# Causal attention rebuilt: scores from two-part float32r, two heads in the halves of the array, masks by matmul, maxima and exponentials over two banks

### What does this kernel compute?

```python
x = x + 0.5 * ffn(layernorm(x), ...)          # base matmul plus adapters of 8 groups
def attn(x, Wq, bq, Wk, bk, Wv, bv, Wo, bo):  # on layernorm(x)
    q = (x @ Wq.T + bq).reshape(b, l, 32, 16).transpose(0, 2, 1, 3)
    k, v = ...                                # the same with Wk, bk and Wv, bv
    scores = jnp.einsum('bhqd,bhkd->bhqk', q, k) / math.sqrt(16)
    scores = jnp.where(jnp.tril(jnp.ones((l, l), bool)), scores, -jnp.inf)
    out = jnp.einsum('bhqk,bhkd->bhqd', jax.nn.softmax(scores, axis=-1), v)
    return out.transpose(0, 2, 1, 3).reshape(b, l, 512) @ Wo.T + bo
x = x + attn(layernorm(x), ...)
x = x + 0.5 * ffn(layernorm(x), ...)
```

### Which lines change?

- q and k are kept as two float32r parts in place of three bf16 parts, and three products of parts are summed instead of six: 48 rows of contraction in place of 96 (50 with the two rows of the maximum, in place of 98).
- Two heads of a pair stand in rows 0 to 63 and 64 to 127 of one tile, so each matmul of scores uses half the rows of the array, and the two heads' matmuls stand one after the other in the program, into two PSUM banks.
- The mask of the maxima is added by four small bf16 matmuls for each pair and diagonal tile. VectorE then takes all maxima by plain reductions over two banks, two heads at a time: 20 a unit in place of 48.
- The exponentials are 20 instructions a unit in place of 24.
- PSUM: maxima and exponentials take turns in three places of two banks; one bank for the values and one for transposes. TensorE's list in a unit is now 20 cycles: maxima scores, exponential scores, and behind six of the cycles the values of two steps at once. The last two steps of a unit's values are made in the next unit.
- ScalarE takes over the first part of the negated maximum. In stage A the cutting of q and k falls from five instructions to two for each tile. The load of the output weights and of stage C's first rows is issued behind the last unit's other work.

```diff
 UNITS = BATCH * NG
 VC = HD + 1
-PARTS = 3
-
-TERMS = [(0, 0), (0, 1), (0, 2), (1, 0), (1, 1), (2, 0)]
+PARTS = 2
+
+PAIRS = HG // 2
+
+TERMS = [(0, 0), (0, 1), (1, 0)]
 KROWS = HD * len(TERMS)
 SROWS = KROWS + 2
+HALF = P // 2
 NPACK = 3
-LOADS = 3 * len(TERMS) + 1
+LOADS = 2 * 2 * len(TERMS) + 1
 QT = SEQ // P
 STEPS = [(c, kt) for c in range(2) for kt in range(CT * (c + 1))]
 NS = len(STEPS)
 DIAG = [s for s, (c, kt) in enumerate(STEPS) if kt >= CT * c]
-PBUF = 3
...
-    return (sb("q", [SROWS, 2, HG, CH], BF16), sb("k", [SROWS, HG, SEQ], BF16), sb("v", [P, QT, HG * VC], F32))
+    return (sb("q", [P, 2, PAIRS, CH], F32R), sb("k", [P, PAIRS, SEQ], F32R), sb("v", [P, QT, HG * VC], F32))
...
     for n, (q_part, k_part) in enumerate(TERMS):
-        at = slice(n * HD, (n + 1) * HD)
-        for c in range(2):
-            src = q_scr[q_part, bass.ds(u * rows, rows), c * CH:(c + 1) * CH].rearrange("(h d) n -> d h n", h=HG)
-            loads.append((q_pack[at, c, :, :], src))
-        src = k_scr[k_part, bass.ds(u * rows, rows), :].rearrange("(h d) n -> d h n", h=HG)
-        loads.append((k_pack[at, :, :], src))
+        for e in range(2):
+            at = slice(e * HALF + n * HD, e * HALF + (n + 1) * HD)
+            src = q_scr[q_part, bass.ds(u * rows, rows), :].rearrange("(r e d) (c n) -> e d c r n", r=PAIRS, e=2, c=2)
+            loads.append((q_pack[at, :, :, :].bitcast(F32), src[e]))
+            src = k_scr[k_part, bass.ds(u * rows, rows), :].rearrange("(r e d) n -> e d r n", r=PAIRS, e=2)
+            loads.append((k_pack[at, :, :].bitcast(F32), src[e]))
...
-                act.activation(w_qkv[n][0][:, :, :], w_raw[n][:, :, :], ACT.Copy).then_inc(w_hi[n].sem, 1)
+                act.activation(w_qkv[n][0][:, :, :], w_raw[n][:, :, :], ACT.Copy,
+                               scale=(float(HD) ** -0.5, 1.0, 1.0)[n]).then_inc(w_hi[n].sem, 1)
...
-                    act.activation(qk[:, j % QKBUF, :], ps[:, 4 + j % 4, :], ACT.Identity,
-                                   bias=b_qk[:, kq, j % NI:j % NI + 1],
-                                   scale=(float(HD) ** -0.5, 1.0)[kq]).then_inc(qk_taken.sem, 1)
+                    act.wait_ge(*parts_out[j % QKBUF][i * (2 * NI // QKBUF) + j // QKBUF - 1])
+                    act.activation(parts[:, j % QKBUF, 0, :], ps[:, 4 + j % 4, :], ACT.Identity,
+                                   bias=b_qk[:, kq, j % NI:j % NI + 1]).then_inc(qk_hi.sem, 1)
...
-                    if j:
-                        second_part(i, j - 1)
-                    act.wait_ge(*qk_taken[n])
-                    act.wait_ge(*parts_out[j % QKBUF][i * (2 * NI // QKBUF) + j // QKBUF - 1])
-                    act.activation(parts[:, j % QKBUF, 0, :], qk[:, j % QKBUF, :], ACT.Copy).then_inc(part1.sem, 1)
-                second_part(i, 2 * NI - 1)
...
-                    dve.wait_ge(*part1[i * 2 * NI + j])
-                    dve.tensor_tensor(rest[:, j % QKBUF, :], qk[:, j % QKBUF, :], parts[:, j % QKBUF, 0, :],
-                                      ALU.subtract).then_inc(rest_ok.sem, 1)
-                    if j:
-                        third_part(i, j - 1)
+                    dve.wait_ge(*qk_hi[i * 2 * NI + j])
+                    dve.scalar_tensor_tensor(out=parts[:, j % QKBUF, 1, :], in0=ps[:, 4 + j % 4, :],
+                                             scalar=b_qk[:, j // NI, j % NI:j % NI + 1],
+                                             in1=parts[:, j % QKBUF, 0, :].bitcast(F32), op0=ALU.add,
...
+FIRST = [(0, 3, (0,), 0, 512), (0, 3, (1,), 0, 512), (0, 2, (0,), 0, 384), (0, 2, (1,), 0, 384),
+         (0, 1, (0, 1), 0, 256), (0, 0, (0, 1), 0, 128)]
+TOP_JOBS = FIRST + [(1, q, (r,), 0, CH) for q in range(CT) for r in range(PAIRS)] + [
+    (1, q, pairs, CH, w) for _, q, pairs, _, w in FIRST]
+
+EXP_JOBS = [(s, pairs) for s, (c, kt) in enumerate(STEPS)
+            for pairs in (((0, 1),) if kt >= CT * c + 2 else ((0,), (1,)))]
+NJ = len(EXP_JOBS)
+assert len(TOP_JOBS) == NJ
+LAST_JOB = [max(i for i, (s, _) in enumerate(EXP_JOBS) if s == step) for step in range(NS)]
+DIAG_JOBS = [i for i, (s, _) in enumerate(EXP_JOBS) if s in DIAG]
+
+VALUES = {2: (10, 11), 5: (0, 1), 8: (2, 3), 11: (4, 5), 15: (6, 7), 19: (8, 9)}
+
+
+def step_width(s):
+    c, kt = STEPS[s]
+    return CH - max(0, kt - CT * c) * P
+
...
+        PLACES, O_BANK, TURN_BANK = 3, 6, 7
...
+            unit(0, 0, 0, True, False)
             with eng.Fori(0, TRIPLES) as i:
-                for r in range(NPACK):
-                    unit(i * NPACK + r, r, i, True, True)
...
+        def top_place(r, i):
+            return (r + 2 * i) % PLACES
+
+        def exp_place(r, i):
+            return (r + 2 * i + 1) % PLACES
+
+        def first_place(i):
+            return (i + 1) % PLACES
+
+        def heads_of(place, pairs, w):
+
+            return ps[:, 2 * place:2 * place + 2, 0:len(pairs) * w].rearrange("p e (r n) -> p e r n", r=len(pairs))
...
             over_units(sp, unit)
+            sp.dma_start(w_out_raw[:, :, :], woT.rearrange("(c p) d -> p c d", p=P)).then_inc(w_loaded.sem, 16)
+            for c in range(2):
+                sp.wait_ge(*o_out[c][UNITS // BATCH - 1])
+            load_chunk(sp, 0, 0, 0, x1_scr, o_scr, o_in, x1_in, o_loaded, x1_loaded)
+            store(UNITS - 1, 1)
...
+            def exps(u, r, j):
+                s, pairs = EXP_JOBS[j]
+                w = step_width(s)
+                if pairs[0] == 0:
+                    act.wait_ge(*pv_made[u * NS + s - PBUF])
+                act.wait_ge(*s_made[u * NJ + j])
+                act.activation(probs[:, s % PBUF, pairs[0]:pairs[-1] + 1, :, 0:w].rearrange("p r e n -> p e r n"),
+                               heads_of(exp_place(r, j), pairs, w), ACT.Exp).then_inc(s_taken.sem, 1)
...
+            def negate(u, c):
+                act.wait_ge(*turned[2 * u + c])
+                act.wait_ge(*neg_in[c][u - 1])
+                act.activation(neg_top[:, c, 0, :], ps[0:HG * CT, TURN_BANK, 0:P], ACT.Copy,
+                               scale=-1.0).then_inc(neg_hi.sem, 1)
+
+            def unit(u, r, i, first, last):
+                for j in range(NJ):
+                    exps(u, r, j)
+                    if j == 1:
+                        negate(u, 1)
+                    if j == 3 and not first:
+                        take_out(u - 1, 1)
+                    if j == 9:
                         take_out(u, 0)
...
-                if what[0] == "max":
-                    _, c, h, q, a, w = what
-                    at = h * CT + q
-                    if a == 0 and w == CH and c == 1:
-                        dve.tensor_reduce(top[:, 1, at:at + 1], ps[:, n_bank, :], AX.X, ALU.max).then_inc(ring_taken.sem, 1)
-                    else:
-                        dve.sem_inc(waited.sem, 1)
-                        dve.tensor_tensor_reduce(ps[:, n_bank, 0:w], ps[:, n_bank, 0:w], causal[:, CH - w:CH], 1.0, FMIN,
-                                                 ALU.add, ALU.max, top[:, 2 * c, at:at + 1]).then_inc(ring_taken.sem, 1)
...
+            def maxima(u, j, place):
+                c, q, pairs, a, w = TOP_JOBS[j]
+                kind = c + (a > 0)
+                dve.wait_ge(*top_made[u * NJ + j])
+                dst = top[:, kind, :].rearrange("p (e r q) -> p e r q", e=2, r=PAIRS)[:, :, pairs[0]:pairs[-1] + 1, q]
+                dve.tensor_reduce(dst, heads_of(place, pairs, w), AX.X, ALU.max).then_inc(top_taken.sem, 1)
+
+            def join_top(u):
+                dve.wait_ge(*top_taken[u * NJ + NJ - 1])
                 dve.tensor_tensor(top[:, 3, :], top[:, 1, :], top[:, 2, :], ALU.max).then_inc(top_ok.sem, 1)
...
+            def negate_rest(u, c):
+                dve.wait_ge(*neg_hi[2 * u + c])
+                dve.scalar_tensor_tensor(out=neg_top[:, c, 1, :], in0=ps[0:HG * CT, TURN_BANK, 0:P], scalar=-1.0,
+                                         in1=neg_top[:, c, 0, :].bitcast(F32), op0=ALU.mult,
+                                         op1=ALU.subtract).then_inc(neg_lo.sem, 1)
+
+            def rows_out(u, c):
+                dve.wait_ge(*o_made[2 * u + c])
+                banks = ps[:, TURN_BANK, :].rearrange("p (n v) -> p n v", v=32)
+                dve.reciprocal(inv[:, c, :].unsqueeze(2), banks[:, :, HD:VC]).then_inc(inv_ok.sem, 1)
+                dve.wait_ge(*inv_ok[2 * u + c])
+                dve.wait_ge(*o_out[c][u - 1])
+                dve.tensor_tensor(o_rows[:, c, :, :], banks[:, :, 0:HD],
+                                  inv[:, c, :].unsqueeze(2).to_broadcast([P, HG * CT, HD]),
+                                  ALU.mult).then_inc(rows_ok.sem, 1)
+
+            def unit(u, r, i, first, last):
+                for j in range(NJ):
+                    if not last:
+                        maxima(u + 1, j, top_place(r, j))
+                    if j == 1:
+                        negate_rest(u, 1)
+                    if j == 7 and not first:
+                        rows_out(u - 1, 1)
```

(227 more changed lines are left out.)

190 lines of the change are left out of this document (65 added, 125 removed).

### What does the profiler show before the change?

One profiled execution on the slowest core, in us unless ns is written; L12 is line 12 of the kernel. 1 busy time (PEld: TensorE's weight loads), 2 busy tenths in 40 slices (PEclk: granted clock), 3 DMA queues, 4 the chain that ended last, 5 costly groups with the idle time before them and its releaser, 6 DMA issues. The chain is left out here.

```text
span 936.7 us, 18586 instructions
## 1 busy us (share of the span) xinstructions
PE 853.4 (91%) x4944; PEld 457.2 (49%) x4944; DVE 686.4 (73%) x1817; ACT 435.0 (46%) x631; POOL 227.8 (24%) x421
## 2 busy tenths in 40 slices
PE   6889898999949999999999999999999976799997
PEld 4777787777812333333333333333333321588885
DVE  4578667587367888888898889888988860455653
ACT  2336143251412666666656665666665655321111
POOL 4224332243041112211221122112221120223321
PEclk9999999999965999999999999999999997799999
DMA  9644342431693674367536753575457032214411
GB/s 284 213 105 135 95 110 94 110 134 50 148 167 44 65 93 61 54 69 91 63 54 65 91 66 54 62 91 70 55 58 92 12 75 72 51 68 112 134 45 45
DMA packets 120608, 83.36 MB, mean 89 GB/s; under 512 B 76416, under 2 KB 100992, under 8 KB 120576
## 3 DMA queue, kind: packets, MB, share of 16 engines
q1 hardware_dynamic: 120576, 82.96, 47.4%
HBM read 52.51 MB, written 30.15 MB: 88 GB/s over the span
## 5 line engine op out<-in xcount | busy, mean ns | idle before, releaser
L936 ACT ACTIVATE b_probs<-ps 128x1024 f32<-128x1024 f32 (+3 forms) x384 | 297.7, 812 | 215.4 <-PE ps L1049 215.3
L975 DVE CUSTOM_DVE_ANT_0 ps<-ps,causal 128x384 f32<-128x384 f32 (+3 forms) x512 | 246.3, 502 | 21.6 <-PE ps L1026 19.9
L922 POOL TENSOR_SCALAR_AFFINE_SELECT b_probs<-b_probs 128x256 f32<-128x256 f32 x256 | 103.7, 408 | 414.8 <-ACT b_probs L936 412.2
L972 DVE TENSOR_REDUCE b_top<-ps 128x1 f32<-128x512 f32 x256 | 175.9, 687 | 18.7 <-PE ps L1026 17.2
L1026 PE MATMUL ps<-b_k_pack,b_q_pack 96*128 96x512 bf16 (+2 forms) x480 | 143.0, 331 | 2.9 <-DVE b_top L975 0.2
L1049 PE MATMUL ps<-b_q_pack,b_k_pack 98*128 98x512 bf16 (+1 forms) x480 | 117.8, 326 | 0.8
L1026 PEld LDWEIGHTS ps<-b_k_pack,b_q_pack 96*128 96x128 bf16 x480 | 42.6, 96 | 133.8 <-DVE b_top L972 57.7
L1026 PE MATMUL ps<-early_k_pack,early_q_pack 96*128 96x512 bf16 (+3 forms) x288 | 93.2, 359 | 12.0 <-PEq L220 9.5
L1063 PE MATMUL ps<-b_probs,b_v_pack 128*17 128x512 f32 (+1 forms) x960 | 100.8, 491 | 0.0
L1049 PE MATMUL ps<-early_q_pack,early_k_pack 98*128 98x512 bf16 (+3 forms) x288 | 73.1, 339 | 15.8 <-DMA early_q_pack<-b_neg_top 13.9
L975 DVE DVE_READ_ACCUMULATOR2_ANT b_top<- 128x1 f32 x512 | 72.0, 141 | 0.0
(11 more groups left out here) (121 smaller groups left out, 1216.3 us busy)
## 6 DMA issues: line engine op xcount, KB each, us to landing
b_q_pack<-q_scr SPq DMA_DIRECT2D x120, 64.0 KB, 4.8
b_k_pack<-k_scr SPq DMA_DIRECT2D x60, 128.0 KB, 5.5
q_scr<-a_parts SPq DMA_DIRECT2D x16, 384.0 KB, 2.6
k_scr<-a_parts SPq DMA_DIRECT2D x16, 384.0 KB, 2.6
early_q_pack<-q_scr SPq DMA_DIRECT2D x72, 64.0 KB, 4.3
early_k_pack<-k_scr SPq DMA_DIRECT2D x36, 128.0 KB, 4.7
v_scr<-a_v_tile SPq DMA_DIRECT2D x16, 272.0 KB, 5.2
a_x_in<-x SPq DMA_DIRECT2D x16, 256.0 KB, 2.7
```

The lines of the kernel that those rows point to most:

```text
L922: pool.affine_select(out=diagonal, in_=diagonal, compare_op=ALU.is_ge, fill=0.0, base=0, pattern=[[0, 2], [1, P]], channel_multiplier=-1). ...
L936: act.activation(probs[:, s % PBUF, 2 * half:2 * half + 2, 0:width], ps[:, S_BANK + 2 * half:S_BANK + 2 * half + 2, 0:width], ACT.Exp).the ...
L972: dve.tensor_reduce(top[:, 1, at:at + 1], ps[:, n_bank, :], AX.X, ALU.max).then_inc(ring_taken.sem, 1)
L975: dve.tensor_tensor_reduce(ps[:, n_bank, 0:w], ps[:, n_bank, 0:w], causal[:, CH - w:CH], 1.0, FMIN, ALU.add, ALU.max, top[:, 2 * c, at:at ...
```

### How fast was the old version?

| | |
|---|---|
| median of three runs | 941.7 us |
| span of the profiled execution | 936.7 us |
| TensorE busy (share of the span) | 853.4 us (91%) |
| VectorE busy | 686.4 us (73%) |
| ScalarE busy | 435.0 us (46%) |
| GpSimd busy | 227.8 us (24%) |
| stage B, about | from 269 us to some 815 us |

### Did it help?

Run time went up by 4.2%.

The changed kernel takes 981.9 us (median of four runs, 974.6 to 983.1) against 941.6 us before; the ratio is 1.0415, with an interval of 1.038 to 1.045. It is 40 us slower. The profiled executions span 980.9 and 936.7 us.

What follows compares the result with a forecast made beforehand. The prediction took VectorE to bound stage B, TensorE close behind, and summed 941.7 - 24 (units) - 14 (last unit's wait) - 6 (first maxima) - 5 (stage A) + 3 (later load) = about 895 us; predicted 892, range 845 to 945.

Steps and rivals of the forecast that it cites:

- VectorE bounds stage B before, with TensorE close behind: Stage B before: VectorE busy 265.6 of 300 us, 27.5 us a unit, sets the pace; TensorE's list waits for it.
- VectorE needs some 24.5 us a unit, ScalarE 20: Stage B after: VectorE's reductions about 22 us, with small operations 24.5; ScalarE's exponentials and copies some 20 us.
- A reduction over 1,024 columns: VectorE's maxima in stage B: about 1.2 us each, the fixed part paid once, against 687 ns for 512 columns.
- The two heads in halves of the array run together in float32r: TensorE's scores in stage B: both halves overlap, as the values' four column groups seem to, so scores cost some 10 us.
- TensorE as a whole: TensorE per unit of stage B: scores some 10 us, values 9.5, masks and transposes 4.5.
- A unit takes 29.5 us, 1.6 less than before: Stage B: no engine over 25 us, plus 5 us of stalls behind values, six of 0.5 to 1.5 us; times 15, 24 us saved.
- TensorE works at the speed of the kernel before: Unstated assumption in stage B's TensorE times: clock unchanged, with no term of its own in the sum.
- Outside the units 25 us are gained and 3 given back: Outside stage B's loop: savings of 14, 6 and 5 us, less 3 for the later load of the output weights.
- 5 were forecast for stage A: Stage A, taken as bound by TensorE: perhaps 5 us saved.
- the first unit's maxima: Outside stage B's loop: these maxima, alone at VectorE's pace, save about 6 us.
- The 13.9 us wait for the maximum's rows in the last unit: Last unit of stage B: this wait, behind stage C's loads, goes; counted as 14 us saved.
- The case in which the prediction saw the kernel end slower: Stage B: float32r halves do not overlap, TensorE about 10 us more a unit, kernel about 1000 us; chance of slower 0.15.

### Why was the prediction wrong?

**The step that failed.** The forecast of about 895 us (942 before) let each of some 15 units of stage B get 1.6 us shorter, and had no term for TensorE's clock: without giving a reason it took all of TensorE's times at the speed of the kernel before. The 14 units that can be compared grew by 60.8 us instead. Of these, 12 us stand even at full clock, where a unit takes 31.85 us and not the 29.5 forecast; the other 49 are granted clock and stalls of TensorE at the turn of its loop.

**The main cause.** The change made the kernel 40 us slower because TensorE lost its full clock in stage B. Before, TensorE's list was nearly without gaps (29.96 of 30.99 us busy in a unit) and it was granted 2.4 GHz in all 14 of these units. After, TensorE is busy for 27.0 of 31.85 us even in the best unit and stands in short waits for VectorE and ScalarE; it is granted 1.2 GHz in short stretches again and again, for a mean of 0.89 of the full clock. The units' lengths follow it: 31.85 us at 1.00, 33.5 at 0.95, 35.2 at 0.90, 38.8 at 0.78, for the same work. That the clock costs the time, and that filling TensorE's gaps gives the clock back, is shown in both directions. With the masks' 64 matmuls a unit left out, the clock was 0.81 and the kernel took 993.9 us, slower than the changed kernel's 981.9. With 36 matmuls a unit added whose result is thrown away, mostly in TensorE's waiting time, it took 974.0 instead of 993.9 us without the masks (clock 0.92 instead of 0.81), and 949.9 instead of 969.6 us with the masks and the loop written out (0.98 instead of 0.91). The added matmuls alone make a unit at full clock longer, 32.80 us against 31.85, so the gain came with the clock and not from the matmuls themselves.

What half the clock does, and how little comes before a fall, is seen in one operation of the changed kernel, the values of two steps, on TensorE's timeline in two units that follow each other:

```profile
455.88 0.50 PE L1030 MATMUL ps<-b_q_pack,b_k_pack 50*128 50x512 f32 x2 [0.88 <-DVE b_top L951]
456.32 1.91 PE L1044 MATMUL ps<-b_probs,b_v_pack 128*17 128x512 f32 x16
462.42 1.70 PE L1044 MATMUL ps<-b_probs,b_v_pack 128*17 128x512 f32 x16
...
487.83 0.50 PE L1030 MATMUL ps<-b_q_pack,b_k_pack 50*128 50x512 f32 x2 [0.89 <-DVE b_top L951]
488.26 2.98 PE L1044 MATMUL ps<-b_probs,b_v_pack 128*17 128x512 f32 x16
...
508.20 3.19 PE L1044 MATMUL ps<-b_probs,early_v_pack 128*17 128x512 f32 x16
511.32 0.79 PE L1008 MATMUL ps<-b_k_pack,b_q_pack 48*128 48x512 f32 x2
```

The first three lines are in the unit at clock 1.00. The next are in the unit after it: the granted clock is 0.98 from 488 to 489 us and 0.50 from 489 to 492, and the longest of the matmuls' waits in that unit, before the fall and behind it, is 0.9 us. At the same place in the unit before, a wait of 0.88 us was followed by no fall, so what tips the clock is not shown. The line at 508.20 is again in a stretch at 0.50; VectorE's next reduction waits behind it and began at 512.16, 3.83 us after the one before it had ended. By the Trainium skill, in "TensorE: Matmul & The Clock Gate", section "A second HAM failure mode: psum-queue depth-cycling", frequent small idle times between groups of matmuls while cycling through PSUM banks are enough to make the clock go back and forth. The trace agrees, with falls in a unit whose waits are 0.9 us at the longest.

**A second, smaller cause: the turn of the loop.** The body of TensorE's loop is three units, and a unit grew from some 203 matmul records to 266; at the loop's turn it now stands still with no engine releasing it:

```profile
424.79 3.02 PE L1044 MATMUL ps<-b_probs,early_v_pack 128*17 128x512 f32 x16
428.81 0.50 PE L1008 MATMUL ps<-b_k_pack,b_q_pack 48*128 48x512 f32 x2 [1.00 <-issue]
...
538.46 0.50 PE L1008 MATMUL ps<-b_k_pack,b_q_pack 48*128 48x512 f32 x2 [2.00 <-issue]
```

The three turns have one such stall each, of 1.00, 2.00 and 2.02 us. Instruction transfers rose from 17 to 47. With the loop written out the kernel took 969.6 us, 12 us less than 981.9: 5 us are the stalls themselves, and the clock of the 14 units rose from 0.89 to 0.91. The stalls are not what makes the clock fall in this kernel: at the first turn it had fallen before the stall (0.50 from 425 us), and with the loop written out it falls in the units there too, which take 35.0 to 35.5 us. With the 36 matmuls a unit added, which elsewhere keep the clock up, a turn cost far more: six stalls of 2.0 to 2.5 us, 13 us together, and 38 us between the loop (988.1 us) and the loop written out (949.9). Without the masks, at 204 matmuls a unit, there are 17 transfers again and no long unit at the turn. The count alone does not tell of a stall: with the loop written out there are 39 transfers. By the Trainium skill, in "Runtime: NRT & Kernel Launch", section "Instruction fetch mechanics", a taken branch to code that is not in the current window must fetch it before the engine goes on, while code in sequence is fetched ahead. The runs agree: in the 14 units of the written-out code, much longer in all, no matmul waits with nothing to release it. That the stalls are the wait for instructions is a reading from this and from the counts; no view shows it directly.

**The steps of the prediction.**

- *VectorE bounds stage B before, with TensorE close behind.* The trace shows the reverse order: in 300 us of stage B before, TensorE was busy for 289.9 us and VectorE for 265.6, and the longest of TensorE's matmul waits was under 1 us. A matmul's time includes its drain, so this is no proof that TensorE was the bound, but taking 4 us a unit off VectorE made no unit shorter, not even at full clock.
- *VectorE needs some 24.5 us a unit, ScalarE 20.* Right: 23.5 and 19.7. A reduction over 1,024 columns takes 1,220 ns, as forecast.
- *The two heads in halves of the array run together in float32r.* Right. Where nothing waits, a pair of matmuls over 512 columns starts 0.23 to 0.34 us after the pair before it (513.22, 513.56 and 513.79 us in the changed kernel's timeline). One float32r matmul of 512 columns took 0.25 us in stage A before (24.2 us for 96), so two one behind the other would take 0.50. TensorE as a whole was forecast at 24 us a unit; busy were 27.0 at full clock, drains included.
- *A unit takes 29.5 us, 1.6 less than before, since the values in front of the next maxima stall VectorE for 5 us.* Wrong in sign, by too small a wait. In the one unit at full clock VectorE is idle for 8.4 of 31.85 us (31.85 less 23.45), 6.7 of them for TensorE, and the three longest of these waits (1.8, 1.7 and 2.0 us) are right behind values of two steps, as forecast. So a unit is 0.85 us longer than the 31.0 before even with no loss of clock: 12 us more for 14 units, where 24 less was forecast for 15. The waits of that unit, with total, times and longest in us:

```profile
ACT b_probs L911 <- PE ps L1030: 12.8, 15, 1.9
PEld ps L1030 <- DVE b_top L951: 7.9, 14, 1.1
PE ps L1030 <- DVE b_top L951: 4.5, 10, 0.9
DVE b_top L951 <- PE ps L1016: 3.7, 3, 1.8
DVE b_top L951 <- PE ps L1008: 3.0, 3, 2.0
```

  TensorE waits for VectorE and VectorE for TensorE in one unit. But the six places of the values are not what sets its length: with the same values spread over twelve places, a unit at clock 0.95 took 33.47 us against 33.48. That the order of maxima and exponentials in three shared places of PSUM lets neither engine run ahead is the likely reason; no run changed that order.
- *TensorE works at the speed of the kernel before.* This was no term of the sum, and it is the step that failed. Of the 60.8 us that 14 units grew, 12 are the full-clock unit. The other 49 are granted clock and loop turns: writing the loop out gave 12 of them back, which leaves an estimate of some 37 for the clock.
- *Outside the units 25 us are gained and 3 given back.* The sign was right, the size some 16 us instead of 22. The first maxima scores came 7.7 us earlier (5 were forecast for stage A), but the first unit's maxima took 21.8 us instead of 24.1, 2.3 less where 6 were forecast. The 13.9 us wait for the maximum's rows in the last unit did go. But stage C's first transposes came at 849.25, 8.6 us after TensorE's last work, where it was 3.8 us before.

At full clock and without the turns the profiled execution would have spanned about 932 us (980.9 less 49) against 936.7 before. This is an estimate that no run reached, and it is 0.5% faster and not the 5% forecast: even with its clock the change would have been worth little.

The case in which the prediction saw the kernel end slower, with units of some 36 us and about 1000 us in all, is near the measured 35.3 and 982 us by luck: its cause was that the halves do not run together, and they do.

### What carries over to other kernels?

Taking work away from an engine that must keep its clock is not free: before counting on less matmul work, see whether TensorE's list stays dense, and read the granted clock unit by unit, not as one mean. When lengths of equal units differ, sort them by clock and by place in the loop before looking for a wait. And when a looped body grows, compare the page's count of instruction transfers, then look at the turn in TensorE's timeline for a wait that nothing releases; writing the loop out tells in one run what the turn costs.

### What did the runs show of the hardware that was not expected?

- Matmuls without use made a kernel faster, twice by 20 us (993.9 to 974.0, and 969.6 to 949.9 us).
- The clock fell to half in a unit in which TensorE's matmuls waited 0.9 us at the longest (from 489 us of the changed kernel), while the unit before, with waits as long (0.88 us), kept the full clock.
- TensorE stood twice for 2.0 to 2.5 us at each turn of a loop with 302 matmuls a unit, once for 1.0 to 2.0 us with 266, and for no time that the trace shows with 204.
- With the same work in other places of its list, the kernel had a lower clock (0.82 against 0.89) and took 1026.1 us instead of 981.9.
